# Cross-attention and mixture-of-experts kernel: the end of phase one in another order

## The chip, the cores and the metric

The kernel runs on one core of one Trainium2 chip. The metric is device time in microseconds (us) of one execution; the median of several runs counts. Engines are named as the profile names them: PE (matmuls), PEld (its weight loads), DVE (vector), ACT (scalar), POOL (GpSimd), SP (issues transfers). SPq and POOLq are transfers that SP and POOL issue.

## The reference, cut to what matters

```python
x = x + tanh(g_xattn) * attention(layernorm(x), ctx, ctx)        # 4096 tokens x 512, 16 heads, 128 keys
logits = layernorm(x) @ router_w.T + router_b                    # 16 experts
vals, idx = top_k(logits, 2); gates = softmax(vals)
flat_e = idx.reshape(-1)
pos = cumsum(one_hot(flat_e)) - 1 at flat_e                      # place of the token in its expert's list
kept = pos < 640                                                 # capacity
slot = flat_e * 640 + pos
packed[slot] = layernorm(x)[token]
expert_out = gelu(packed @ w1 + b1) @ w2 + b2                    # 16 experts, 512 -> 2048 -> 512
x = x + tanh(g_ffn) * sum over the token's two slots of expert_out[slot] * gate
```

The place of a token in its expert's list is a running count over all tokens, so the groups of tokens are placed one after the other, and no expert can start before the last token has its slot.

## The kernel before, in words

Phase one works through 8 groups (g = 0 to 7) of 512 tokens, each of 4 tiles (t) of 128 tokens. A group goes through 8 slots (j); in a slot PE makes the scores of one token tile for 8 heads, ACT their exponentials, DVE the reciprocals of the sums, POOL multiplies by them (L640), PE turns the probabilities (turn_probs, L1002) and ACT copies them out (take_pT, L758). The groups are software-pipelined: the table SLOTS and the lists in SIDE set which piece of which earlier group stands in which slot, and each engine's program is written out in that order. There is no scheduler: an engine takes its instructions in the order of the code, and semaphores make it wait.

For a group the pieces are: context (probabilities times values, four chunks c of 128 features, each split into a high part oT_h by ACT and a low part oT_l by DVE), output (12 products for a token tile: 4 chunks x 3 products of high and low parts), residual, layer norm (row statistics, a Newton iteration for the inverse root of 3 rounds, L1409 to L1411, then normalise, L1417), the router (transposed rows, rw_sb products "blocks", ACT copy, products with sum_blocks "logits"), choice of two experts, counts (matmuls over the chosen mask), and "place", five parts t 0 to t 4 on DVE (L1519), which end with the group's slot numbers and gates in the tiles dest and entry. POOL then writes them to the slot table in DRAM by 8 indirect transfers a group (scatter, L631 to L636). Since there is one pair dest and entry, DVE may write the next group's only after POOL has seen the transfers of the group before land (semaphore scattered, then entry_free; L656 to L658). The last group has a pair of its own (last_dest, last_entry).

After slot 7 of group 7 nothing new comes in, and the end of phase one is written out by hand (PE L1168 to L1197, ACT L853 to L865, DVE L1723 to L1749): context chunks 1 to 3, outputs, residuals, layer norm and router of group 7, and the router's rest and the placing of group 6. All 8 banks of PSUM are used there by a fixed table (L439 to L444). POOL first does the last probabilities, adds the output bias to the residual rows (add_bo, L628), then scatters groups 5, 6 and 7. After that it waits for all transfers, loads expert 0's piece of the table, gathers its rows (L684), and PE starts phase two with them (turn_row, L1205). SP stores rows as they come and then loads the first experts' weights (8 transfers of 512 KB, more as buffers come free).

Phase two runs 16 experts: gather, up product, gelu, down product, weighted rows added to the output.

## Time and profile before

| | |
|---|---|
| median of 3 runs | 1962.11 us (1960.97 to 1962.4) |
| profiled execution | 1967.3 us, its span 1965.6 us |
| busy in the span: PE, DVE, ACT, POOL | 94%, 62%, 58%, 25% |
| chain that ended last, by engine | PE 81%, DVE 9%, issue 4%, ACT 2%, POOL 1%, DMA 1% |
| slot 7 of group 7 ends | about 452 us |
| last transfer of the slot table issued | 518.0 us |
| first matmul of phase two | 527.8 us |

Times in the rows are microseconds from the start of the span. The page's averages cover the whole span; the change touches 75 us of it, from about 450 to 528, so the rows are taken from there. In the timeline a row is: start, duration, engine, line, operation, tiles (out<-in), shape, count, and in brackets how long the engine had been idle before it and what released it.

### The profile page before, as it was taken

Reading aid. Unit: us, or ns where it says so; the run is one execution under the profiler, and the core shown is the slowest. Engines: PE = TensorE matmul, PEld = TensorE weight load, DVE = VectorE, ACT = ScalarE, POOL = GpSimd, SP = SyncE. Lnnn points to the kernel's source line nnn. Section 1 sums busy time; section 2 is a strip of 40 time slices with the busy share of each in tenths; the row PEclk is TensorE's granted clock in tenths of the full one; section 3 lists DMA queues with packets and bytes.
Section 4 is the critical chain, followed back from the end, with each engine's and each line's share of the span. In section 5 each row is a group of like instructions: output and inputs, shape, how many; then the busy total and the mean of one; then the engine's idle time right before and its main releaser. Section 6 shows DMA issues by size and latency. Waiting matters only on the chain.

```text
span 1965.6 us, 31177 instructions
## 1 busy us (share of the span) xinstructions
PE 1843.8 (94%) x9682; PEld 1560.4 (79%) x9683; DVE 1224.5 (62%) x3244; ACT 1136.0 (58%) x2439; POOL 488.2 (25%) x351
## 2 busy tenths in 40 slices
PE   7899999997399999999999999999999999999996
PEld 5677777775297889889988988888888888998895
DVE  6578888866266554684486458665655556448643
ACT  4777777774165544674475457665655555448543
POOL 1432555553402030221032011311303031203301
PEclk8899999998599999999999999999999999999998
DMA  6022221112434351453255235544525252426512
GB/s 230 22 86 86 77 83 48 64 65 97 137 132 131 121 145 66 137 162 116 85 169 147 100 84 189 165 114 138 148 102 152 99 144 96 133 81 181 154 64 27
DMA packets 83990, 225.06 MB, mean 114 GB/s; under 512 B 12577, under 2 KB 13217, under 8 KB 83954
## 3 DMA queue, kind: packets, MB, share of 16 engines
q1 hardware_dynamic: 63042, 181.18, 26.2%
q0 software_dynamic: 20912, 43.42, 10.6%
q8 instruction: 20, 0.33, 0.1%
q14 instruction: 16, 0.13, 0.0%
HBM read 184.04 MB, written 40.52 MB: 114 GB/s over the span
## 4 chain that ended last, share of the span: by engine, by line
PE 81%; DVE 9%; issue 4%; ACT 2%; POOL 1%; DMA 1%; DVEq 0%; SPq 0%; POOLq 0%; ACTq 0%
PE banks L940 14%; PE banks L942 14%; PE banks L941 14%; PE banks L1251 10%; PE banks L1252 10%; PE banks L1253 10%; PE banks L1002 2%; PE banks L1205 2%; ACT prob L748 1%; PE banks L1237 1%; PE banks L1236 1%; PE banks L1014 1%; DVE stats L1385 1%; DVE nmax L1448 1%; POOL slot_table L634 1%
## 5 line engine op out<-in xcount | busy, mean ns | idle before, releaser
L1785 DVE TENSOR_TENSOR h_l<-h_f,h_h 128x768 fp32r<-128x768 f32 (+2 forms) x272 | 247.2, 911 | 548.9 <-ACT h_h L896 548.1
L895 ACT ACTIVATE h_f<-banks,b_cur 128x768 f32<-128x768 f32 (+2 forms) x272 | 235.5, 866 | 458.8 <-PE banks L942 458.4
L940 PE MATMUL banks<-xT_h,w_h 128*128 128x384 f32 (+4 forms) x1344 | 445.0, 331 | 8.5 <-issue 6.9
L942 PE MATMUL banks<-xT_h,w_l 128*128 128x384 f32 (+4 forms) x1344 | 443.6, 330 | 0.0
L941 PE MATMUL banks<-xT_l,w_h 128*128 128x384 f32 (+4 forms) x1344 | 443.1, 330 | 0.0
L704 POOL DMA_INDIRECT out_rows<-y_w,tab_cur x80 | 141.1, 1764 | 979.1 <-DVE y_w L1811 964.5
L1251 PE MATMUL banks<-w_h,h_h 128*128 128x512 f32 x896 | 354.9, 396 | 6.3 <-DVE h_l L1785 6.1
L1252 PE MATMUL banks<-w_l,h_h 128*128 128x512 f32 x896 | 351.1, 392 | 0.0
L1253 PE MATMUL banks<-w_h,h_l 128*128 128x512 f32 x896 | 349.9, 391 | 0.0
L940 PEld LDWEIGHTS banks<-xT_h,w_h 128*128 128x128 f32 x1344 | 254.4, 189 | 35.3 <-issue 8.7
L941 PEld LDWEIGHTS banks<-xT_l,w_h 128*128 128x128 f32 x1344 | 254.5, 189 | 16.9
L942 PEld LDWEIGHTS banks<-xT_h,w_l 128*128 128x128 f32 x1344 | 254.6, 189 | 10.4
L885 ACT ACTIVATE w_h<-raw_w 128x512 fp32r<-128x512 f32 x258 | 163.0, 632 | 130.2 <-PE banks L1253 96.8
L896 ACT ACTIVATE h_h<-banks,b_cur 128x768 fp32r<-128x768 f32 (+2 forms) x272 | 233.4, 858 | 0.0
L748 ACT ACTIVATE prob<-banks,nmax 128x128 f32<-128x128 f32 x512 | 180.3, 381 | 45.7 <-DVE nmax L1448 45.2
L1251 PEld LDWEIGHTS banks<-w_h,h_h 128*128 128x128 f32 x896 | 168.7, 188 | 38.0 <-DVE h_l L1785 7.5
L1253 PEld LDWEIGHTS banks<-w_h,h_l 128*128 128x128 f32 x896 | 168.4, 188 | 36.7
L1252 PEld LDWEIGHTS banks<-w_l,h_h 128*128 128x128 f32 x896 | 168.8, 188 | 27.7
L640 POOL TENSOR_TENSOR prob<-prob,rinv 128x1024 f32<-128x1024 f32 x64 | 121.4, 1898 | 250.8 <-DVE rinv L1456 250.8
L1770 DVE TENSOR_TENSOR w_l<-raw_w,w_h 128x512 fp32r<-128x512 f32 x258 | 176.5, 684 | 8.7 <-ACT w_h L885 8.2
L1764 DVE TENSOR_TENSOR w_l<-raw_w,w_h 128x512 fp32r<-128x512 f32 x258 | 176.2, 683 | 0.2 <-ACT w_h L873 0.2
L873 ACT ACTIVATE w_h<-raw_w 128x512 fp32r<-128x512 f32 x258 | 162.6, 630 | 8.4 <-DVEq L1758 8.4
(205 smaller groups left out, 2626.6 us busy)
## 6 DMA issues: line engine op xcount, KB each, us to landing
raw_w<-in_w SPq DMA_DIRECT2D x258, 512.0 KB, 4.1
out_rows<-x SPq DMA_DIRECT2D x33, 256.0 KB, 2.9
x_sb<-in_x SPq DMA_DIRECT2D x8, 1024.0 KB, 6.3
xr<-in_x SPq DMA_DIRECT2D x8, 1024.0 KB, 8.2
xn_rows<-xn SPq DMA_DIRECT2D x28, 256.0 KB, 2.1
b_sb<-in_b SPq DMA_DIRECT2D x16, 256.0 KB, 10.8
xg<-xn_rows,tab_next POOLq DMA_INDIRECT x85, 3.8
xn_rows<-x SPq DMA_DIRECT2D x5, 256.0 KB, 5.8
```

Source lines behind the costliest of these rows:

```text
L748: ins = act.activation(prob[:, j % 2, h, :], psum[:, 2 * (j % 2) + bank, (h % HQ) * KEYS:(h % HQ + 1) * KEYS], ACT.Exp, bias=nmax[:, j % 2 ...
L895: act.activation(h_f[:, u % 2, cols], h_filling(u)[:, cols], ACT.Gelu, bias=bias)
L896: return act.activation(h_h[:, u % 2, cols], h_filling(u)[:, cols], ACT.Gelu, bias=bias)
L940: pe.matmul(dst, ah, bh, start=(i == 0), stop=False)
L941: pe.matmul(dst, ah, bl, start=False, stop=False)
L942: ins = pe.matmul(dst, al, bh, start=False, stop=(i == n - 1))
L1251: pe.matmul(y, hh, wh, start=first, stop=False, skip_group_check=not first)
L1252: pe.matmul(y, hh, wl, start=False, stop=False, skip_group_check=not first)
L1253: ins = pe.matmul(y, hl, wh, start=False, stop=True, skip_group_check=not first)
L1764: dve.tensor_tensor(w1_l[:, n], raw1[:, r, n * D:(n + 1) * D].rearrange("p (c n) -> p c n", c=DC), f32(w1_h[:, n]), ALU.subtract).then_inc ...
L1770: dve.tensor_tensor(w2_l[:, n], raw2[:, r, n * D:(n + 1) * D], f32(w2_h[:, n]), ALU.subtract).then_inc(w2_split, 1)
L1785: return dve.tensor_tensor(h_l[:, u % 2, cols], h_f[:, u % 2, cols], f32(h_h[:, u % 2, cols]), ALU.subtract)
```

## The change

It changes what happens between slot 7 of group 7 and the first expert, in five parts.

1. PE: the outputs were made in two halves per token tile (chunks 0 and 1, then chunks 2 and 3). Now chunk 0 is made for all four tiles as soon as possible, chunk 1 for tiles 0 and 1, and then the last probabilities are turned; the router blocks of group 6 stand behind the turning, and chunk 1 of tiles 2 and 3 and the logits of group 6 behind context chunks 2 and 3. The count matmuls of group 6 move behind all outputs.
2. PE and ACT: the router products of group 7 are made per token tile of 128 columns instead of once for 512.
3. DVE: parts t 3 and t 4 of placing group 5 are taken out of slot 7 of group 7 (`hold`) and stand behind the layer norm of group 6 (t 3) and behind context chunk 1 (t 4). The reciprocals for the last probabilities stand ahead of context chunk 1. The counts of group 6 and all five parts of its placing now stand behind the layer norm of group 7.
4. POOL: the bias is added in two halves, the first between the last two softmax multiplications, the second after the last.
5. Group 6 now uses last_dest and last_entry, group 7 dest and entry; so POOL no longer waits for the landing of group 6's transfers ahead of group 7's. The two updates of tok_f and trash_f after group 7's placing are left out.

```diff
-        X2T_BANK = {(G - 2, 2): 4, (G - 2, 3): 5, (G - 1, 0): 4, (G - 1, 1): 5, (G - 1, 2): 6, (G - 1, 3): 7}
+        X2T_BANK = {(G - 2, 2): 4, (G - 2, 3): 5, (G - 1, 0): 4, (G - 1, 1): 6, (G - 1, 2): 7, (G - 1, 3): 0}
...
@@ POOL, step
-                        add_bo(g - 1)
+                        if isinstance(g, int) and g == G:
+                            add_bo(g - 1, TPG // 2, TPG)
+                        else:
+                            add_bo(g - 1)
+                    if j == NHALF - 1 and isinstance(g, int) and g == G - 1:
+                        add_bo(g, 0, TPG // 2)
                     if 1 <= j < 1 + TPG and w.has(3):
-                        scatter(g - 3, j - 1)
-                    if j == 6 and w.has(3):
+                        if isinstance(g, int) and g == G + 1:
+                            scatter(g - 3, j - 1, last_dest, last_entry)
+                        else:
+                            scatter(g - 3, j - 1)
+                    if j == 6 and w.has(3) and not (isinstance(g, int) and g == G + 1):
                         pool.wait_ge(scattered, (g - 2) * (16 * 2 * TPG))
                         pool.sem_inc(entry_free, 1)
...
@@ ACT, the end
+            def last_blocks(t):
+                act.wait_ge(end_blocks_filled, t + 2)
+                act.activation(lgT[:, t * P:(t + 1) * P], psum[:, LAST_BLOCK_BANKS[t], 0:P], ACT.Copy)\
+                    .then_inc(end_blocks_drained, 1)
...
@@ PE, the end
             end_context(1)
             turn_probs(G - 1, NHALF - 2)
             end_rows(G - 2, 2)
+            for t in range(2):
+                end_output(t, 0)
+            pe.wait_ge(exp_done, NHALF * G)
+            for t in range(2, TPG):
+                end_output(t, 0)
             pe.wait_ge(end_context_drained, 1)
             end_rows(G - 2, 3)
-            end_output(0, 0)
-            end_output(1, 0)
-            end_blocks(G - 2)
-            pe.wait_ge(exp_done, NHALF * G)
-            end_output(2, 0)
-            end_logits(G - 2)
-            end_output(3, 0)
+            for t in range(2):
+                end_output(t, 1)
             turn_probs(G - 1, NHALF - 1)
+            end_blocks()
             end_context(2)
             end_context(3)
+            end_logits()
+            for t in range(2, TPG):
+                end_output(t, 1)
+            pe.wait_ge(end_context_drained, DC - 1)
+            for t in range(TPG):
+                end_output(t, 2)
+                end_output(t, 3)
             pe.wait_ge(end_logits_drained, 1)
             end_counts(G - 2)
-            pe.wait_ge(end_context_drained, DC - 1)
-            for t in range(TPG):
-                end_output(t, 1)
-            for t in range(TPG):
-                if t == 1:
-                    pe.wait_ge(end_counts_drained, 1)
+            for t in range(3):
                 end_rows(G - 1, t)
             pe.wait_ge(end_output_drained, TPG)
-            end_blocks(G - 1)
-            end_logits(G - 1)
+            last_blocks(0)
+            end_rows(G - 1, 3)
+            last_blocks(1)
+            last_logits(0)
...
@@ DVE, the end
+            w = Work(G - 1)
+            place(w, G - 3, 3)
+            reciprocals(G - 1, NHALF - 1)
             end_context(1)
-            reciprocals(G - 1, NHALF - 1)
-            end_logits(G - 2)
+            place(w, G - 3, 4)
             end_context(2)
             end_context(3)
-            end_counts(G - 2)
-            place(None, G - 2, 0)
-            place(None, G - 2, 1)
+            end_logits(G - 2)
...
-            for part in range(2, 5):
-                place(None, G - 2, part)
+            end_counts(G - 2)
+            for part in range(5):
+                place(None, G - 2, part, last_dest, last_entry)
             end_logits(G - 1)
             end_counts(G - 1)
             for part in range(5):
-                place(None, G - 1, part, last_dest, last_entry)
+                place(None, G - 1, part)
```

In the new code `end_output(t, c)` makes the three products of one chunk, where before `end_output(t, part)` made six, those of two chunks.

PE, from the last scores on; L1145 are the transposed rows of group 6, L1135 to L1137 the outputs, L1151 the blocks, L1002 the turned probabilities. Before:

```order
L1145 MATMUL banks<-ident,xn 128x128 [waits xn2_ready,end_context_drained]
...
L1135 MATMUL banks<-wo_h,oT_h 128x512
...
L1151 MATMUL banks<-x2T,rw_sb 32x512 [waits end_rows_drained]
...
L1135 MATMUL banks<-wo_h,oT_h 128x512 [waits exp_done]
...
L1158 MATMUL banks<-sum_blocks,x2T 128x16 [waits end_blocks_drained]
...
L1002 MATMUL banks<-ident,prob 128x128 [waits pT_taken,prob_ready]
```

The same place after the change, where L1162 are the rows, L1152 to L1154 the outputs, L1168 the blocks and L1020 the turned probabilities:

```order
L1162 MATMUL banks<-ident,xn 128x128 [waits xn2_ready]
...
L1152 MATMUL banks<-wo_h,oT_h 128x512
...
L1152 MATMUL banks<-wo_h,oT_h 128x512 [waits exp_done]
...
L1162 MATMUL banks<-ident,xn 128x128 [waits xn2_ready,end_context_drained]
...
L1152 MATMUL banks<-wo_h,oT_h 128x512
...
L1020 MATMUL banks<-ident,prob 128x128 [waits pT_taken,prob_ready]
```

Twelve output products (chunk 0 of four tiles) now stand ahead of the second set of rows instead of behind it, six (chunk 1 of two tiles) between it and the turning, and blocks and logits have moved behind the turning.

POOL, from the softmax multiplication of slot 6 on; L640 (L642) is that multiplication, L628 (L629) the bias, L634 (L636) the scatter. Before:

```order
L640 TENSOR_TENSOR prob<-prob,rinv 128x1024 [waits scattered,rinv_ready]
L640 TENSOR_TENSOR prob<-prob,rinv 128x1024 [waits rinv_ready]
L628 TENSOR_TENSOR xr<-xr,bo_sb 128x2048 [waits xr_loaded]
L634 DMA slot_table<-entry,dest 19072x2 [waits entry_ready]
```

After:

```order
L642 TENSOR_TENSOR prob<-prob,rinv 128x1024 [waits scattered,rinv_ready]
L629 TENSOR_TENSOR xr<-xr,bo_sb 128x1024 [waits xr_loaded]
L642 TENSOR_TENSOR prob<-prob,rinv 128x1024 [waits rinv_ready]
L629 TENSOR_TENSOR xr<-xr,bo_sb 128x1024 [waits xr_loaded]
L636 DMA slot_table<-entry,dest 19072x2 [waits entry_ready]
```

Half of the bias sum has moved into the stretch in which DVE finishes the layer norm of group 6.

DVE in that stretch; L1411 (L1455) ends the Newton iteration, L1417 (L1461) normalises, L1546 to L1553 (L1590 to L1597) are part t 3. Before:

```order
L1411 SCALAR_TENSOR_TENSOR x_rstd<-newton,x_rstd 128x2 [waits dve_step]
L1546 TENSOR_SCALAR den<-gexp 128x4 [waits gexp_done,dve_step]
...
L1553 TENSOR_TENSOR den<-gk 128x4 [waits dve_step]
L1417 TENSOR_SCALAR xn<-x,x_mean_var,x_rstd 128x512 [waits dve_step,xn2_stored0,work_filled1]
L1417 TENSOR_SCALAR xn<-x,x_mean_var,x_rstd 128x512 [waits dve_step,xn2_stored1,work_filled0]
L1556 TENSOR_SCALAR den<-den 128x4 [waits dve_step]
```

After:

```order
L1455 SCALAR_TENSOR_TENSOR x_rstd<-newton,x_rstd 128x2 [waits dve_step]
L1461 TENSOR_SCALAR xn<-x,x_mean_var,x_rstd 128x512 [waits dve_step,xn2_stored0,work_filled1]
L1461 TENSOR_SCALAR xn<-x,x_mean_var,x_rstd 128x512 [waits dve_step,xn2_stored1,work_filled0]
L1590 TENSOR_SCALAR den<-gexp 128x4 [waits gexp_done,dve_step]
...
L1597 TENSOR_TENSOR den<-gk 128x4 [waits dve_step]
L1500 RECIPROCAL rinv<-prob_sums 128x8 [waits exp_done]
L1751 TENSOR_TENSOR oT_l<-banks,oT_h 128x512 [waits o_hi]
L1600 TENSOR_SCALAR den<-den 128x4 [waits dve_step]
```

The normalised rows of group 6 now come ahead of part t 3, and the reciprocals and the low part of context chunk 1 ahead of part t 4.

## Rows read from the trace of the kernel before

**Rows 1.** Chain that ended last, 430 to 560 us: start, duration, what.
```profile
500.43 7.48 DMA slot_table<-entry,dest
...
517.98 2.12 DMA slot_table<-last_entry,last_dest
```

**Rows 2.** Timeline of POOL.
```profile
441.10 1.89 POOL L640 TENSOR_TENSOR prob<-prob,rinv 128x1024 f32<-128x1024 f32 x1 [1.32 <-DVE rinv L1456]
...
451.56 1.90 POOL L640 TENSOR_TENSOR prob<-prob,rinv 128x1024 f32<-128x1024 f32 x1 [2.96 <-DVE rinv L1456]
458.99 1.90 POOL L640 TENSOR_TENSOR prob<-prob,rinv 128x1024 f32<-128x1024 f32 x1 [5.54 <-DVE rinv L1456]
460.85 4.56 POOL L628 TENSOR_TENSOR xr<-xr,bo_sb 128x2048 f32<-128x2048 f32 x1
...
491.52 0.96 POOL L634 DMA_INDIRECT slot_table<-entry,dest  x1 [16.03 <-DVE trash_f L1569]
...
500.43 0.97 POOL L634 DMA_INDIRECT slot_table<-entry,dest  x1 [0.31 <-issue]
508.81 1.23 POOL L634 DMA_INDIRECT slot_table<-last_entry,last_dest  x1 [7.41 <-DMA slot_table<-entry,dest]
...
517.98 0.97 POOL L634 DMA_INDIRECT slot_table<-last_entry,last_dest  x1 [0.30 <-issue]
```

**Rows 3.** Timeline of PE.
```profile
456.50 0.66 PE L1145 MATMUL banks<-ident,xn 128*128 128x128 f32 x4 [1.71 <-DVE xn L1417]
...
459.62 0.77 PE L1135 MATMUL banks<-wo_h,oT_h 128*128 128x512 f32 x1
...
464.94 1.07 PE L1151 MATMUL banks<-x2T,rw_sb 128*32 128x512 f32 x8
465.94 0.50 PE L1135 MATMUL banks<-wo_h,oT_h 128*128 128x512 f32 x1
...
467.44 0.96 PE L1158 MATMUL banks<-sum_blocks,x2T 128*128 128x16 f32 x8
...
469.73 1.03 PE L1002 MATMUL banks<-ident,prob 128*128 128x128 f32 x8
471.88 1.93 PE L1127 MATMUL banks<-probT,v_cur 128*32 128x512 f32 x16 [1.11 <-ACT probT L758]
...
475.25 0.50 PE L1135 MATMUL banks<-wo_h,oT_h 128*128 128x512 f32 x1 [0.85 <-DVE oT_l L1701]
```

**Rows 4.** Timeline of DVE.
```profile
442.24 0.77 DVE L1409 TENSOR_TENSOR newton<-x_rstd 128x2 f32<-128x2 f32 x1
...
453.05 0.43 DVE L1409 TENSOR_TENSOR newton<-x_rstd 128x2 f32<-128x2 f32 x1
...
454.48 0.17 DVE L1546 TENSOR_SCALAR den<-gexp 128x4 f32<-128x4 f32 x1
...
455.90 1.00 DVE L1417 TENSOR_SCALAR xn<-x,x_mean_var,x_rstd 128x512 f32<-128x512 f32 x2
...
477.20 0.74 DVE L1720 SCALAR_TENSOR_TENSOR xr<-banks,tanh_gx,xr 128x512 f32<-128x512 f32 x1
...
487.81 0.16 DVE L1538 TENSOR_SCALAR kept<-pk 128x8 f32<-128x8 f32 x1
...
490.55 0.17 DVE L1569 TENSOR_SCALAR trash_f<-trash_f 128x8 f32<-128x8 f32 x1
495.59 0.22 DVE L1707 TENSOR_TENSOR logits<-banks,rb_sb 128x64 f32<-128x64 f32 x1 [4.88 <-PE banks L1158]
...
499.41 0.29 DVE L1715 COPY counts<-banks 128x128 f32<-128x128 f32 x1 [1.20 <-PE banks L1166]
...
504.38 0.16 DVE L1569 TENSOR_SCALAR trash_f<-trash_f 128x8 f32<-128x8 f32 x1
```

**Rows 5.** Windows: us, busy of PE, PEld, DVE, ACT, POOL, PEclk, DMA.
```profile
457.00:465.00 8.00, 6.29 (x22) 4.59 (x24) 1.80 (x11) 1.55 (x3) 6.01 (x2) 0.57 0.17 66
```

**Rows 6.** DMA issues from 514 to 515 us: tiles, count, us to landing.
```profile
slot_table<-last_entry,last_dest POOLq DMA_INDIRECT x1, 2.6
```

More of the change, by code:

```diff
@@ L668, in _ @@
             for t in range(TPG):
-                scatter(G - 1, t, last_dest, last_entry)
+                scatter(G - 1, t)
             pool.wait_ge(scattered, G * (16 * 2 * TPG))
@@ L861, in _ @@
             end_gate(G - 2)
-            for t in range(TPG):
+            for t in range(3):
                 end_rows(G - 1, t)
-            end_blocks(G - 1)
+            last_blocks(0)
+            end_rows(G - 1, 3)
+            for t in range(1, TPG):
+                last_blocks(t)
             end_gate(G - 1)
@@ L1562, in place @@
                     if to is dest:
-                        dve.wait_ge(entry_free, g + 1)
+                        dve.wait_ge(entry_free, g + 1 if w is not None else G - 1)
                     dve.tensor_copy(to[:], dest_f[:])
@@ L1566, in place @@
                         dve.tensor_copy(what[:, k, :, 0], tok_f[:])
-                    link(dve.tensor_scalar(what[:, :, :, 1].bitcast(F32), gk[:], tgf[:, 0:1], None, ALU.mult))
+                    ins = dve.tensor_scalar(what[:, :, :, 1].bitcast(F32), gk[:], tgf[:, 0:1], None, ALU.mult)
+                    if isinstance(g, int) and g == G - 1:
+                        ins.then_inc(entry_ready, 1)
+                        return
+                    link(ins)
                     dve.tensor_scalar(tok_f[:], tok_f[:], float(GT), None, ALU.add)
@@ L1632, in step @@
                     for name in after_max:
-                        piece(w, g, name)
+                        if not hold or name not in HELD:
+                            piece(w, g, name)
                     for u in after:
@@ L1637, in step @@
                     for name in after_all:
-                        piece(w, g, name)
+                        if not hold or name not in HELD:
+                            piece(w, g, name)
                     if j == 1 and isinstance(g, int) and g == 0:
@@ L1693, in _ @@
             base += links_of(LOOP[0]) * (LOOP[1] - LOOP[0])
-            for g in range(LOOP[1], G):
+            for g in range(LOOP[1], G - 1):
                 step(g, base)
                 base += links_of(g)
-            steps.enter(base)
+            step(G - 1, base, hold=True)
             def end_context(c):
```

79 lines of the change are left out of this document (50 added, 29 removed).

## The prediction

> **What bounds the kernel now.** I read the page first: PE is busy 94% of the span, so 75 us at the end of phase one can matter only if PE stands idle there. It does: its last product of phase one releases DVE's counts at 499.41 [rows 4], and phase two starts at 527.8. So the question is what the first expert waits for. The chain that ended last answers it [rows 1]: in time order it goes through POOL's scatters of group 6, 7.48 us for the last of them to land, the scatters of group 7, 2.12 us to land, then table, gather, PE. The timeline of POOL gives the sizes [rows 2]: eight scatters from 491.52 to 500.43, a start every 1.27 us (8.91 / 7); an idle of 7.41 until 508.81; eight more, the last at 517.98. Ahead of them POOL sat idle 16.03 us for DVE to finish placing group 6. So the end of phase one is a chain of two pieces: PE and DVE up to the placing of group 6, and POOL from there. What follows in phase two is the same program and I let it shift as a whole.
>
> Upstream of the placing, the timelines of PE and DVE [rows 3, 4] show the last probabilities turned at 469.73, the contexts at 471.88, the 24 outputs of chunks 2 and 3 from 475.25, the normalised rows ready at 487.81, the slot numbers of group 6 ready at 490.72 (490.55 + 0.17). POOL takes them up 0.80 later. The windows show why the turning is late: PE's clock averages 0.57 from 457 to 465 [rows 5], that is the 1.2 GHz level for nearly all of it. It fell after PE had idled 1.71 us before 456.50 and had only eight small products between there and 459.62 [rows 3]. Twelve outputs took 5.32 us there (459.62 to 464.94), where six took 1.50 at full clock (465.94 to 467.44).
>
> **Part 1 and 3: the last probabilities turned earlier.** Ahead of the turning now stand one set of rows, 12 outputs, a second set of rows and 6 outputs; blocks and logits are behind it. The first rows need DVE's normalise. Part t 3 no longer stands ahead of it, so it could start at 454.48 instead of 455.90 [rows 4].
>
> But here POOL has a new piece. Half of the bias sum (4.56 / 2 = 2.28 us, [rows 2]) starts when the multiplication of slot 6 ends, at 453.46 (451.56 + 1.90). DVE is then in the Newton iteration, small operations like the one at 454.48, which takes 0.17 us. The two that began while POOL was multiplying took longer and ended with it: 442.24 + 0.77 = 443.01 against POOL's 441.10 + 1.89 = 442.99, and 453.05 + 0.43 = 453.48 against 453.46 [rows 2, 4]. So an operation of this kind doesn't run beside a POOL sum; it waits for its end. In the kernel before no such operation stood beside the bias sum at 460.85. Now the Newton iteration does, and I let it stand still for 2.28 us: 1.00 us of it was left at 453.48, so the normalise starts at 453.48 + 2.28 + 1.00 = 456.8, which is 0.9 later than before instead of 1.4 earlier.
>
> The Trainium skill, page "SBUF — State Buffer", section "Who interferes with whom", says the same as a rule: a DVE instruction with two inputs in SBUF shares a port with GpSimd instructions that read SBUF, and one of them fully blocks until the other is done. By that rule this change's half sum costs what I take; it speaks against the change, and the two rows agree with it. Without the rule and the rows the sum would be the one of the second case below.
>
> PE starts the rows 0.60 after DVE's start (456.50 − 455.90), at 457.4. From there at full clock 0.66 + 3.0 + 0.66 + 1.5 = 5.8 us lead to 463.2; all at half clock 0.8 + 5.32 + 0.8 + 2.66 = 9.6 lead to 467.0 (0.8 for rows at half clock is my estimate between 0.66 and its double). PE now idles for about 2.6 us (from 456.50 − 1.71 = 454.8 to 457.4). Its work behind that is unbroken, and in the trace the clock came back after some microseconds of such work. So I take the middle, 465.1. The other input, the last multiplication, doesn't decide: DVE's reciprocals follow normalise (1.00) and part t 3 (1.42) at 459.2, POOL is done by 461.3. **Gain 4.6 us** (469.73 to 465.1), bounds 2.7 and 6.5. Part t 4 waits on DVE behind POOL's last multiplication and second half sum, to about 465; behind it stand the low parts of chunks 2 and 3, wanted at the turning + 4, and POOL's scatters of group 5, which couldn't start before 465.4 (460.85 + 4.56) before and are done ten microseconds before group 6 comes. It hides.
>
> **From the turning to the 24 outputs.** Before, 5.52 us (469.73 to 475.25). Now the contexts start 2.15 behind the turning, as before (blocks, 1.07, lie under ACT's copy of the probabilities); they take 1.93, the logits of group 6 0.96, six outputs 1.50: 6.54 us. ACT's and DVE's splitting of chunk 3, for which PE waited 0.85, is hidden by these. **Loss 1.0.** The 24 outputs, residuals, statistics and Newton to the last normalise stay as they are, 12.56 us (475.25 to 487.81), since the residuals follow PE tile by tile. The choice of group 6 (499.41 − 1.20 − 495.59 = 2.62 us of DVE, [rows 4]) now stands just ahead of the first residual; it takes the place of counts and parts t 0 and t 1. It ends about 7.4 behind the turning, and the first residual is due at 8.5 (6.54 + 477.20 − 475.25): hidden. If that cover goes, what is over comes on top.
>
> **Placing group 6.** Counts and all five parts now stand behind the normalise: 5.13 us (499.41 to 504.54), and POOL's 0.80 on top, 5.93; before, 487.81 to 491.52, 3.71. **Loss 2.2.**
>
> **POOL's two batches.** Before, 26.46 us from first to last start (491.52 to 517.98). Now 15 starts of 1.27, 19.1. The first scatter of the second batch, beside DVE's splitting of weights, took 1.23 where the others took 0.97; that splitting now falls among running scatters and I give it 0.5. **Gain 6.9.** This asks that group 7's entries are ready when POOL is through group 6's, 5.93 + 8 x 1.27 = 16.1 behind the normalise. Before, they were ready at 16.7 (504.54 − 487.81), and POOL would start at 17.5. The router by tiles (part 2) lets blocks, copies and logits of the early tiles go while the late ones are turned. It has to bring 1.4 of the 7.78 us from 487.81 to 495.59. I take it that it does; bounds 0 and 1.4 loss. Beyond 1.4 it brings nothing: POOL is then the bound. DVE is busy with placing for 5.13 of these 7.78 us in any case.
>
> **Landing.** The last scatter landed in 2.12 us [rows 1], one amid the second weight loads in 2.6 [rows 6]. The second weight loads follow DVE's end of phase one, which moves up less than POOL's last scatter, so the two come nearer to each other. I take 2.6, **loss 0.5**; bounds 2.1 and the 7.48 of the batch under the first loads.
>
> **Sum:** −4.6 + 1.0 + 2.2 − 6.9 + 0.5 = **−7.8 us**. Against the profiled execution, 1967.3 us (span 1965.6 and 1.7 around it), 1959.5; that execution is 5.2 above the median of the runs, and the same difference from 1962.1 gives **1954.3 us**. The unknown terms alone give from −10.2 (turning −1.9, landing −0.5) to +0.4 (turning +1.9, landing +4.9, entries +1.4).
>
> **Rivals.**
> 1. DVE is not held by the half sum, because the sum starts late or the handover between the two lets the small operations pass. Normalise at 454.48, rows at 455.1, PE never idle long, full clock: turning at 455.1 + 5.8 = 460.9, gain 8.8 instead of 4.6. Sum −12.0, 1950.1 us. For it: the bias rows' load must have landed by 453.5, which no row shown proves, and between two POOL operations there is a gap in which something may slip. Against: both waiting operations in the trace ended with POOL's. Chance 0.20.
> 2. The last scatters queue behind the second weight loads as the first batch did behind the first: 7.5 instead of 2.6 to land. Sum −2.9, 1959.2 us; nearly the same if the turning doesn't come earlier at all (−3.2). For it: the wait removed was a wait for these very transfers, which the same DMA engines must still carry. Against: rows 6. Chance 0.13.
> 3. Slower: PE's clock, fallen in the 2.6 us of idle, stays at 1.2 GHz through the outputs. Then the turning is at 467.0 (+1.9), contexts take 1.9 more, logits 1.0, the six outputs 1.2 and the 24 outputs 4.6 (4 x (2.66 − 1.50)): −7.8 + 10.6 = +2.8, 1964.9 us. It decides from where the half clock outlasts the turning long enough to cost 6 us, most of the outputs. For it: one long idle and short ones behind it (waits for the copied probabilities). Against: before, 5 us of unbroken outputs brought it back. Chance 0.05.
>
> The forecast has 0.60; 0.02 is for what I don't see.
>
> **Numbers.** Faster by over 0.2% means over 3.9 us, about what a measurement of this kernel can tell from no change. The forecast lies beyond it for 0.57 of its 0.60, rival 1 wholly, rival 2 for a third: 0.82. Within 0.2%: 0.14, with most of rival 2 and of rival 3. Slower: 0.04. The range reaches from just below rival 1 to rival 2: 1948.5 to 1959.5 us.
>
> **What would show it.** Right: the chain has no landing between the batches; sixteen scatters (and nothing between them) 1.27 apart; placing of group 6 ends 5 us behind the last normalise; the turning at 463 to 467. The stall: an operation of the Newton iteration of over 2 us ending with POOL's half sum; if all stay at 0.16, rival 1. The windows from 457 to 482 give the clock. Wrong: the last scatter landing in over 5 us (rival 2), POOL idle between the batches for DVE (entries late), or a first matmul of phase two less than 4 us earlier.

## The result

| | before | after |
|---|---|---|
| median of 20 runs each | 1962.23 us (1959.47 to 1968.6) | 1959.45 us (1955.67 to 1963.59) |
| ratio, 95% interval | | 0.9983, 0.9976 to 0.999 |
| profiled execution, its span | 1967.3, 1965.6 us | 1961.47, 1959.8 us |

The change saves 2.8 us by the medians (3.3 by the ratio, 1.96 to 4.7 by its interval). The forecast was 7.8 us saved. A second comparison, on another chip (e14 below), gave 0.9977, so 4.5 us.

### The end of phase one in the profile after

The programs are alike up to the scores of slot 7 of group 7. The last of these matmuls starts at 448.06 here and at 451.47 before, so 3.41 us of what the two profiles differ by was there before any changed instruction. In the profiles of the experiments the same matmul starts anywhere from 446.4 to 452.1. I therefore read every later time from it ("behind the last scores"). In the timeline of PE in the kernel before it is this row:

```profile
451.47 0.40 PE L942 MATMUL banks<-kbd_h,qT_l 128*128 128x512 f32 x1
```

Timelines of PE, then DVE, then POOL in the kernel after follow; the first row is the last score, and the others answer to [rows 2 to 4]:

```profile
448.06 0.40 PE L960 MATMUL banks<-kbd_h,qT_l 128*128 128x512 f32 x1
...
453.89 0.66 PE L1162 MATMUL banks<-ident,xn 128*128 128x128 f32 x4 [2.52 <-DVE xn L1461]
...
455.28 0.63 PE L1152 MATMUL banks<-wo_h,oT_h 128*128 128x512 f32 x1
...
459.86 0.40 PE L1152 MATMUL banks<-wo_h,oT_h 128*128 128x512 f32 x1
...
460.56 1.04 PE L1020 MATMUL banks<-ident,prob 128*128 128x128 f32 x8
...
462.71 1.92 PE L1145 MATMUL banks<-probT,v_cur 128*32 128x512 f32 x16
...
466.95 0.39 PE L1152 MATMUL banks<-wo_h,oT_h 128*128 128x512 f32 x1
```

```profile
450.09 2.28 DVE L1454 TENSOR_TENSOR newton<-newton,neg_half_var 128x2 f32<-128x2 f32 x1
...
453.29 1.07 DVE L1461 TENSOR_SCALAR xn<-x,x_mean_var,x_rstd 128x512 f32<-128x512 f32 x2
...
477.55 1.91 DVE L1461 TENSOR_SCALAR x_sb<-xr,x_mean_var,x_rstd 128x512 f32<-128x512 f32 x4
...
493.57 0.36 DVE L1611 TENSOR_SCALAR entry<-gk,tanh_gf 128x8 f32<-128x8 f32 x1
```

```profile
448.15 1.90 POOL L642 TENSOR_TENSOR prob<-prob,rinv 128x1024 f32<-128x1024 f32 x1 [2.96 <-DVE rinv L1500]
450.00 2.35 POOL L629 TENSOR_TENSOR xr<-xr,bo_sb 128x1024 f32<-128x1024 f32 x1
...
485.32 0.97 POOL L636 DMA_INDIRECT slot_table<-last_entry,last_dest  x1 [13.82 <-DVE trash_f L1617]
...
494.26 0.97 POOL L636 DMA_INDIRECT slot_table<-last_entry,last_dest  x1 [0.30 <-DVE entry L1611]
495.54 0.97 POOL L636 DMA_INDIRECT slot_table<-entry,dest  x1 [0.30 <-issue]
...
504.85 0.96 POOL L636 DMA_INDIRECT slot_table<-entry,dest  x1 [0.31 <-issue]
```

The stall is there, an operation of the Newton iteration of 2.28 us that ends with POOL's half sum (450.09 + 2.28 = 452.37, 450.00 + 2.35 = 452.35). PE idled 2.52 us ahead of the rows. About 1 us after it had started again its clock fell to the 1.2 GHz level (an output starts 0.43 us behind the one ahead of it, and 0.23 at full clock), and it came back at about 458.3. The sixteen scatters run through. In the chain, the landing between the two batches of [rows 1] is gone, and that behind the second has grown (start, duration, what):

```profile
504.85 3.74 DMA slot_table<-entry,dest
...
509.27 2.48 DMA tab_next<-slot_table
```

### Where the gain went: the first expert

Phase two's first matmul is at 516.12, before at 527.75: 11.63 earlier, 8.22 of it behind the last scores. But the spans differ by 5.8, not 11.6. The rest is given back in three experts. Timelines of PE at the start of phase two, of before and then of after (the second row of each is the first up product of expert 0):

```profile
533.10 1.09 PE L1205 MATMUL banks<-ident,xg 128*128 128x128 f32 x4 [0.30 <-DMA xg<-xn_rows,tab_next]
535.20 0.68 PE L940 MATMUL banks<-xT_h,w_h 128*128 128x384 f32 x1 [1.01 <-issue]
```

```profile
520.64 2.08 PE L1249 MATMUL banks<-ident,xg 128*128 128x128 f32 x7
526.92 0.68 PE L958 MATMUL banks<-xT_h,w_h 128*128 128x384 f32 x1 [4.21 <-issue]
```

PE stands 4.21 us for "issue", for nothing that the profile shows as a semaphore, where it stood 1.01. The page has it too, in the idle time ahead of this line:

```profile
L958 PE MATMUL banks<-xT_h,w_h 128*128 128x384 f32 (+4 forms) x1344 | 445.7, 332 | 10.9 <-issue 10.4
```

Before, that entry reads 8.5 with 6.9 of issue. The chain that ended last goes through it, behind ACT's and DVE's splitting of the gathered rows (start, duration, what):

```profile
524.08 2.84 issue
526.92 0.68 PE banks L958
```

In the DMA view of after, stretch 523 to 526.5, stands one packet of the queue that carries instructions (packets, MB, share); before, from 530 to 534.9, there is none:

```profile
q8 instruction: 1, 0.02, 1.7%
```

The trace also records the branches of PE's sequencer, which the views leave out. Three compare-and-branch instructions lead to expert 0's piece of code. The last of them took 3.55 us in after and 0.23 us in before, and in both kernels the first product starts 0.4 us after its end.

From expert to expert the starts (first turning of gathered rows) differ between before and after by 11.63, 8.75, 7.34, 5.95 us and from then on by about 6.2. So expert 0 gives back 2.88, expert 1 1.41 and expert 2 1.39. In the last two it is the clock: windows of after, columns as in [rows 5], show 0.57 in expert 1 and expert 2, where PE had just idled 3.4 and 2.8 us for issue; before, the same pauses cost a stretch at 0.57 in expert 1 alone, and shorter.

```profile
601.00:609.00 8.00, 6.31 (x18) 5.65 (x19) 3.00 (x6) 1.92 (x5) 6.58 (x4) 0.57 0.62 125
690.00:694.00 4.00, 3.35 (x11) 3.36 (x12) 2.07 (x4) 0.01 (x1) 3.39 (x3) 0.57 0.59 73
```

### The profile page after: what moved, and what is told of

Same layout as the page of the kernel before. It is cut to its first block, busy times and chain, and to the rows that moved or that the text cites. A ratio compares the mean times of both kernels' runs of the same rounds, so it can differ in the third digit from the quotient of the medians.

```text
span 1959.8 us, 31226 instructions
## 1 busy us (share of the span) xinstructions
PE 1839.4 (94%) x9706; PEld 1559.0 (80%) x9707; DVE 1230.2 (63%) x3242; ACT 1136.9 (58%) x2442; POOL 491.1 (25%) x352
## 4 chain that ended last, share of the span: by engine, by line
PE 80%; DVE 9%; issue 5%; ACT 4%; POOL 1%; DMA 1%; DVEq 0%; SPq 0%; POOLq 0%; ACTq 0%
PE banks L958 14%; PE banks L960 13%; PE banks L959 13%; PE banks L1295 10%; PE banks L1296 10%; PE banks L1297 10%; ACT prob L758 2%; PE banks L1249 2%; PE banks L1020 1%; PE banks L1280 1%; PE banks L1281 1%; PE banks L1032 1%; DVE nmax L1492 1%; DVE stats L1429 1%; POOL slot_table L636 1%
## 5 line engine op out<-in xcount | busy, mean ns | idle before, releaser
L958 PE MATMUL banks<-xT_h,w_h 128*128 128x384 f32 (+4 forms) x1344 | 445.7, 332 | 10.9 <-issue 10.4
L642 POOL TENSOR_TENSOR prob<-prob,rinv 128x1024 f32<-128x1024 f32 x64 | 121.5, 1898 | 245.2 <-DVE rinv L1500 245.2
```

What stands on the lines that cost most here:

```text
L958: pe.matmul(dst, ah, bh, start=(i == 0), stop=False)
```

## The experiments

Theory (placement): PE's code for phase two consists of arms, one piece of code for each number of steps that an expert's rows take, and a branch leads to the arm. The changed end of phase one is longer on PE (12 more router matmuls in the program, 24 more matmul records and 24 more weight loads in the profile), which moves phase two's code in memory, and from its new place the first arm has to be fetched when the branch is taken. Rivals: the stall is chance; it follows from phase two's beginning earlier; it follows from something else in the new order. Beside that, parts 4 and 5 of the change were undone, part 5 was also done alone, and of part 3 the moved placing of group 5 was undone. Parts 1 and 2 have no run of their own.

**e1: the code moved by instructions that only take room.** This kernel and e2, e5, e6, e7 and e8 repeat a wait that is already satisfied, at a place where PE idles; two waits make one instruction.

```diff
             pe.wait_ge(phase1_done, 3)
+            for _ in range(464):
+                pe.wait_ge(phase1_done, 3)
```

 Placement theory: the first product of expert 0 waits about 1.0 us for issue instead of 4.2, as before the change, and the time falls by about 3 us, to 1956.5. Chance theory (how long TensorE waits for issue there, and how long it is at half clock, differs from execution to execution): the stall may be anything from 1 to 4 us and the timed ratio to the changed kernel is 1. Rival, timing: the stall comes from TensorE's arriving 11 us earlier than before, and stays at 4.2 us.

Measured: 1953.42 us, 0.9961 (0.9948 to 0.9974). The stall is gone; expert 0's first product waits for DVE, as it should. The 232 instructions took so long that they released PE only at 516.54, so the start of phase two gained nothing over the changed kernel here (69.9 us behind the last scores, 68.1 there).

```profile
516.54 4.50 PE L1251 MATMUL banks<-ident,xg 128*128 128x128 f32 x20 [31.67 <-issue]
521.84 0.68 PE L958 MATMUL banks<-xT_h,w_h 128*128 128x384 f32 x1 [0.80 <-DVE xT_l L1829]
```

Its queue of instructions carried 21 packets instead of 20. That fits one packet of room but doesn't prove it, since e7 and e8, which both add 128 instructions, carried 19 and 21. Timing as a cause is out: this PE began at 516.54, the changed kernel's at 516.12.

**e2: the kernel before, moved by 24 instructions** (the same edit with `range(48)` in the kernel before).

> The kernel before with 48 satisfied waits (24 instructions) added at the same place, so that phase two's code lies where it lies in the changed kernel, and nothing else changes. Placement theory: the stall ahead of expert 0's first product grows from 1.0 to about 4.2 us, and the time by about 3 us, to 1965. Chance and timing theories: the time stays within 0.5 us of before, and the stall at 1.0 us (timing) or at any value (chance).

Measured: 1962.03 us, 1.0008 (0.9998 to 1.0018); no stall (0.89 us, for DVE). The theory missed here, by its count: I had taken 24 instructions for the 12 matmuls. The page's counts (x9706 against x9682 on PE, and the same 24 more on PEld) say 48.

**e5: the kernel before, moved by 48** (`range(96)`).

> The kernel before with 96 satisfied waits (48 instructions) on TensorE between the end of phase one and the first turning. The changed kernel executes 24 more matmul records and 24 more weight loads than the kernel before ahead of that place, so by the placement theory in its corrected form (the jump to expert 0's arm waits for code where the arm begins two packets of 16 KB past the jump, and not where it begins one past) this kernel has phase two where the changed kernel has it, and expert 0's first product waits about 4 us for issue instead of 1; time +2 to +4 us on before, 1963 to 1966. Rival (the stall comes with something else of the change, such as the sequencer's running ahead through the 24 output products): no wait over 1.1 us there, time as before.

Measured: 1965.99 us, 1.0014 (1.0005 to 1.0023), slower than before by 2.7 us (1.0 to 4.5). The kernel before now has the stall of the changed one, and nothing of the change:

```profile
525.59 2.13 PE L1207 MATMUL banks<-ident,xg 128*128 128x128 f32 x8 [0.38 <-DMA xg<-xn_rows,tab_next]
531.63 0.68 PE L940 MATMUL banks<-xT_h,w_h 128*128 128x384 f32 x1 [3.91 <-issue]
```

**e6 and e7: the changed kernel moved by 64 and by 128** (`range(128)`, `range(256)`).

> The changed kernel with 64 instructions of satisfied waits at the same place. From the jump to expert 0's arm are 355 instructions, 1.39 packets; so the jump should cross two packet bounds for about 100 of each 256 places. The changed kernel stalls and 24 instructions ahead of its place nothing does, so 64 further should still stall: 3.5 to 4.3 us, time as the changed kernel, 1959. Rival (any padding that is executed lets the code be brought in time, or the stall is chance): no stall.

> The same with 128 instructions. Placement theory: beyond the 100 places, so no stall over 1.1 us and a time about 3 to 5 us below the changed kernel, 1954 to 1956. Rival by chance: any stall.

Measured: e6 1960.72 us, 0.9988 (0.998 to 0.9997), stall 4.06. e7 1961.33 us, 0.9981 (0.9969 to 0.9992), stall 3.53. So neither 64 nor 128 instructions executed ahead cure it, which leaves place as the cause in e1. But e7 contradicts my 100 of 256 places: the stall holds over 128 at least. How the fetching decides is not settled.

**e9: expert 0's arm directly behind the branch**, nothing executed in addition.

```diff
-                with pe.If(found <= arms[half - 1]):
-                    choose(e, found, arms[:half])
-                with pe.Else():
-                    choose(e, found, arms[half:])
+                if FIRST_ARM in arms[half:]:
+                    with pe.If(found > arms[half - 1]):
+                        choose(e, found, arms[half:])
+                    with pe.Else():
+                        choose(e, found, arms[:half])
+                else:
...
+            FIRST_ARM = 6
```

> The changed kernel, and in TensorE's phase two the arms (one piece of code for each number of steps an expert's rows take) are laid out so that the one that expert 0 takes (6 steps) begins 6 instructions behind the branch instead of 355; each arm is reached by the same comparisons as before or their opposites, and nothing is executed in addition. Placement theory: no wait of expert 0's first product for issue beyond about 1 us, and a time 3 us below the changed kernel, 1956.5. Rival (the waits of the satisfied-wait kernels changed the stall because they were executed, not because of where the code lies): the stall stays at 4 us.

Measured: 1953.95 us, 0.9946 (0.9928 to 0.9963). No stall, and no packet of instructions beside the branch (the next comes between 526.5 and 527):

```profile
520.31 2.25 PE L1249 MATMUL banks<-ident,xg 128*128 128x128 f32 x8 [0.20 <-DMA xg<-xn_rows,tab_next]
523.01 0.68 PE L958 MATMUL banks<-xT_h,w_h 128*128 128x384 f32 x1 [0.44 <-DVE xT_l L1835]
```

The 7 us to the changed kernel were more than a stall of 4.2 can be, so I repeated it with three others on one chip.

**e13 to e16: the layout without a stall to remove, and the repeats.**

> The kernel before with only TensorE's arms laid out so that the one of expert 0 lies directly behind the branch. In the kernel before that arm's first product waited 1.0 us for issue, so by the placement theory there is next to nothing to gain: 0 to 0.5 us. Rival: laying the arms out anew is worth 3 us or more by itself (the changed kernel with it was 7 us faster than without, where the stall accounts for 3.3): 1958.

> The changed kernel as it is, on the same chip as the kernels beside it: a stall of 3.5 to 4.3 us ahead of expert 0's first product, 68 to 69.4 us from the last scores to the first turning of gathered rows, ratio 0.998 to before.

> The changed kernel with expert 0's arm directly behind the branch, again, to be read against the changed kernel on the same chip. Placement theory with the stall's own size: 3.3 us (0.17%) below it; if the 7 us of the earlier comparison hold, 0.37% below.

> The same with the whole bias sum. Its phase two began 4 us earlier than in the kernel above it, yet it was timed the same. If that was the chance of TensorE's clock in the first experts, it is 3 to 4 us (0.2%) below that kernel here; if the earlier start is really lost behind it, the same time.

Measured: e14 1958.07 us, 0.9977 (0.9967 to 0.9987), stall 3.72; e15 1955.56, 0.9964 (0.9951 to 0.9978), no stall; e16 1952.46, 0.9955 (0.994 to 0.997). e15 is 2.5 us below e14, which fits the stall's own size, and the 7 us were mostly chance. e16 lies 3.1 us below e15 by the medians and 1.8 by the ratios; the intervals overlap, so that the earlier start is kept is likely and not shown by the times. e13 gave 1983.92 us, 1.0086 (1.0049 to 1.0123): five of its eight timed executions took 1984 to 1989 us at a granted clock of 0.969 to 0.973, the other three 1960.2, 1960.9 and 1965.6 at 0.977 to 0.979, and the profiled one is of these. Those three show no gain beyond 2 us, in line with placement; what the slow five are I did not find out.

The branch itself shows the same in all eighteen profiles. In the nine with the stall (after, e4 to e8, e11, e12, e14) the last compare-and-branch ahead of expert 0 took 1.95 to 3.55 us, and a packet of the instruction queue was under way during it. In before, e1, e2 and e3 it took 0.22 to 0.23 us, in the five with the arm directly behind it (e9, e10, e13, e15, e16) under 0.07, and in none of these nine was a packet under way.

**e4: POOL's bias sum whole again.**

```diff
-                        if isinstance(g, int) and g == G:
-                            add_bo(g - 1, TPG // 2, TPG)
-                        else:
-                            add_bo(g - 1)
-                    if j == NHALF - 1 and isinstance(g, int) and g == G - 1:
-                        add_bo(g, 0, TPG // 2)
+                        add_bo(g - 1)
```

> The changed kernel with POOL's sum of the bias for the last group whole again and behind the last normalisation, as before the change. If the stall of 2.28 us that VectorE shows beside the first half of that sum is on the path, the turning of the last probabilities comes up to 2 us earlier, and the whole sum of 4.6 us then stands beside VectorE's reciprocals and choice instead (the second half stalled one operation there by 1.5 to 2.2 us); net gain 0 to 2 us at the start of phase two. Rival: the whole sum delays the context's parts and the choice by as much as it frees, and the residual then waits for it: 0 to +2 us. The program of TensorE is that of the changed kernel, so the stall ahead of expert 0 stays at about 4 us by the placement theory.

Measured: 1955.11 us, 0.9968 (0.9955 to 0.998), phase two 64.03 us behind the last scores. Timelines of DVE and of PE in e4:

```profile
450.08 0.16 DVE L1449 TENSOR_TENSOR newton<-newton,neg_half_var 128x2 f32<-128x2 f32 x1
...
451.17 1.07 DVE L1456 TENSOR_SCALAR xn<-x,x_mean_var,x_rstd 128x512 f32<-128x512 f32 x2
...
455.71 4.30 DVE L1598 TENSOR_TENSOR gk<-gk,den 128x4 f32<-128x4 f32 x1
```

```profile
451.77 0.66 PE L1157 MATMUL banks<-ident,xn 128*128 128x128 f32 x4 [0.40 <-DVE xn L1456]
...
456.86 1.04 PE L1015 MATMUL banks<-ident,prob 128*128 128x128 f32 x8
```

The Newton step takes 0.16 us instead of 2.28, PE idles 0.40 instead of 2.52 and keeps its full clock, and the turning is 8.8 us behind the last scores (8.80 to 8.82 in all four kernels with the whole sum) instead of 10.9 to 12.5. Now another small operation of DVE is held, for 4.30 us, and this costs nothing: it is group 5's placing. Half a bias sum, split to spread the work, held the one chain that mattered, and it cost 3.2 us of turning (12.0 to 8.8 on the mean).

Those 3.2 us have two parts, for the changed kernel's turning takes one of two values. It is at 12.5 in after, e6, e9 and e15, and at 10.9 in e1, e7, e11 and e14, with the same stall of 2.27 or 2.28 us and the same pause of PE, 2.51 or 2.52, in all eight. Windows of after and then of e14, the same program, columns as in [rows 5], and the turning of e14, whose last scores start at 448.15:

```profile
457.00:458.00 1.00, 1.00 (x4) 0.81 (x3) 0.93 (x3) 0.00 (x0) 1.00 (x2) 0.50 0.00 0
457.00:458.00 1.00, 1.00 (x8) 0.85 (x7) 0.93 (x3) 0.12 (x1) 1.00 (x2) 1.00 0.00 0
```

```profile
459.07 1.04 PE L1020 MATMUL banks<-ident,prob 128*128 128x128 f32 x8
```

In the four at 10.9 the clock never left its full level, and the half sum costs 2.1 us, about its own length. In the four at 12.5 the clock fell behind the pause, which costs 1.6 more.

The start of phase two moved by more than the 0 to 2 us that I had expected. The time followed less surely: by the ratios the whole sum gives 2.9 us (e4 against after), 2.6 (e8 against e7), 0.2 (e10 against e9) and 1.8 (e16 against e15), and the intervals of each pair overlap.

**e8 and e10: whole sum with 128 instructions, whole sum with e9's layout.**

> The changed kernel with POOL's bias sum whole behind the last normalisation (as before the change) and the 128 instructions. Of the two alone, the whole bias sum took the changed kernel's 1959.5 to 1955.1 in an earlier run, and moving phase two's code took it to 1953.4. If the two are separate terms, this one comes to about 1950 to 1951; if the whole bias sum was faster by chance of the clock alone, 1953.5.

> The same with POOL's bias sum whole behind the last normalisation. From the last scores to the first turning of gathered rows the changed kernel took 68.1 us and with the whole sum 64.0, so about 3 to 4 us less than the kernel above, and no stall: 1952.5 to 1953.5. If the terms don't add, 1955.

Measured: e8 1958.0 us, 0.9968 (0.9955 to 0.998), with a stall of 2.59 left, as with 128 in e7, so it misses the expected 1950 to 1951 and can't say whether the terms add. e10 1953.76 us, 0.9945 (0.9932 to 0.9958), no stall, phase two 64.86 behind the last scores. Its time is that of e9, though phase two starts 4.5 us earlier behind the last scores than there; its profile shows PE at half clock for about 7 us in each of experts 1 and 2, e9's for about 3 us in expert 2 alone. With e16, the same kernel, it is below both kernels of the comparison.

**e3: the kernel before with part 5 alone.**

```diff
-                        scatter(g - 3, j - 1)
-                    if j == 6 and w.has(3):
+                        if isinstance(g, int) and g == G + 1:
+                            scatter(g - 3, j - 1, last_dest, last_entry)
+                        else:
+                            scatter(g - 3, j - 1)
+                    if j == 6 and w.has(3) and not (isinstance(g, int) and g == G + 1):
...
-                scatter(G - 1, t, last_dest, last_entry)
+                scatter(G - 1, t)
```

> The kernel before with the last part of the change alone: the seventh group's destinations and entries in tiles of their own and no wait for the landing of its scatters. TensorE's program is instruction for instruction that of before. The scatters of the last group then follow at once (the wait was 7.5 us), if their entries are ready: group 7's entries were ready after that wait at the latest, so the start of phase two moves forward by 4 to 7.5 us. Placement theory: all of it reaches the end, 1962.2 - 6 = 1956. Timing theory (phase two, begun earlier, waits longer in its first experts): about 3 us are lost again, 1959.

Measured: 1959.54 us, 0.9991 (0.998 to 1.0001). The expected 4 to 7.5 us at the start of phase two did not come. Of the 7.4 us of wait, 3.97 came back as a wait for group 7's entries, and the landing at the end grew. The turning is at 17.1 here, as in e5 and e13, and against these phase two starts 0.7 to 1.8 us earlier. Timeline of POOL in e3:

```profile
499.59 0.97 POOL L634 DMA_INDIRECT slot_table<-entry,dest  x1 [3.97 <-DVE trash_f L1572]
...
512.91 0.91 POOL L681 DMA_DIRECT2D tab_next<-slot_table  x1 [3.45 <-DMA slot_table<-entry,dest]
```

**e11: the changed kernel with part 5 undone** (the reverse of that edit).

> The changed kernel with the wait for the landing of group 6's scatters back, and the tiles as before. By the prediction's sum this part was worth 6.9 us less 0.5: from the last scores to the first turning 68.1 + 6.4 = 74.5 us, time 1965.5. Rival: once everything before the scatters is earlier, the landing (7.5 us in the kernel before) hides partly behind nothing, for the entries of group 7 are ready 1.6 us before POOL is done with group 6; so the full wait of 7.5 us: 75.5 us. A third: a wait of 2 to 4 us only, if the 7.5 us was the load of the second weights at that moment: 71.

Measured: 1961.03 us, 0.9985 (0.9977 to 0.9994), which is the ratio of the changed kernel. Phase two starts 68.92 us behind the last scores. That lies within the 67.1 to 69.4 of the changed kernel, but this profile is one of those whose clock did not fall, and against the others of that kind (e7, e14) it is 1.2 to 1.8 us late. All three expectations were too high. Timeline of POOL in e11:

```profile
497.16 0.97 POOL L636 DMA_INDIRECT slot_table<-last_entry,last_dest  x1 [4.72 <-DMA slot_table<-entry,dest]
...
508.88 0.91 POOL L685 DMA_DIRECT2D tab_next<-slot_table  x1 [1.83 <-DMA slot_table<-last_entry,last_dest]
```

The wait it has back is 4.72 us, not 7.4, and its last landing holds POOL 1.83 us, where every kernel without the wait shows 3.0 to 4.7. The windows say why the end is longer without it. Of after, and then of e11:

```profile
502.00:506.00 4.00, 0.00 (x0) 0.00 (x0) 0.00 (x0) 0.00 (x0) 2.90 (x3) 0.50 0.83 290
```

```profile
497.00:503.00 6.00, 0.00 (x0) 0.00 (x0) 0.05 (x1) 0.00 (x0) 4.62 (x5) 0.50 0.65 211
503.00:507.00 4.00, 0.00 (x0) 0.00 (x0) 0.00 (x0) 0.00 (x0) 3.09 (x4) 0.50 0.16 13
```

In after the second burst of weights (290 GB/s up to 506) lies on the last scatters, issued by 504.85; in e11 it is over when the last ones go out (13 GB/s from 503 on, the last at 506.08).

**e12: two pieces of group 5's placing back in VectorE's last step.**

```diff
-            step(G - 1, base, hold=True)
+            steps.enter(base)
...
-            w = Work(G - 1)
-            place(w, G - 3, 3)
...
-            place(w, G - 3, 4)
```

> The changed kernel with the last two pieces of group 5's placing back in VectorE's last step, ahead of the last reciprocals, instead of behind them. They are some 2 us of small operations. If VectorE is what the turning of the last probabilities waits for, the turning comes 1 to 2 us later and with it phase two, time +1 to +2; if VectorE stands in the stall beside POOL's half bias sum anyway, the order of its pieces changes nothing there: 0.

Measured: 1962.51 us, 0.9989 (0.998 to 0.9999). The stall of 2.29 us is there as before, and yet the normalise comes at 454.85 instead of 453.29, 1.3 us later behind the last scores; group 6's first scatter is 1.4 later. Stall and pieces add. The time is 1.2 us above the changed kernel's by the ratios, within the noise.

The main times of all profiles, in us behind the last scores (ranges over the profiles of kernels that have the part in question alike; POOL's wait is the idle ahead of the table's load):

| | turning | group 6's first scatter | table's load | wait ahead of it | first turning of phase two |
|---|---|---|---|---|---|
| before, e2, e5, e13 | 17.0 to 18.3 | 38.8 to 40.1 | 66.9 to 69.3 | 1.8 to 1.9 | 73.7 to 76.3 |
| e3 | 17.1 | 38.9 | 66.1 | 3.5 | 73.0 |
| after, e6, e7, e9, e14, e15 | 10.9 to 12.5 | 35.7 to 37.3 | 60.2 to 62.4 | 3.5 to 4.7 | 67.1 to 69.4 |
| e11 | 10.9 | 35.8 | 62.1 | 1.8 | 68.9 |
| whole bias sum: e4, e8, e10, e16 | 8.8 | 33.5 to 33.6 | 57.2 to 58.7 | 3.1 to 4.7 | 64.0 to 65.6 |

Expert 0 took 75.5 to 78.2 us in the nine profiles with the stall (mean 77.3) and 72.4 to 75.1 in the nine without (mean 73.9). Experts 1 and 2 together took 198.8 to 205.2 us, and 202.4 and 202.3 on the mean of the two sets: what they gave back in the pair of profiles was chance, and so is most of the scatter between runs.

## Why the prediction was wrong

**The step that failed** is the last sentence of the first part: "What follows in phase two is the same program and I let it shift as a whole." It is the same program in another place in memory, and with the fetch of expert 0's arm it gives back about 3 us. This is shown by e5, which has the stall without the change, and by e9 and e15, which have the change without the stall. The mean start of phase two moved by 6.6 us (74.9 to 68.3 over the two rows of the table above); less some 2.6 (e5's expert 0, 77.3, against 74.7 on the mean of before, e2, e3 and e13) that is 4.0, between the two measurements of 2.8 and 4.5.

**The sum up to phase two** came out as 8.2 in the pair of profiles, where I had 7.8, and row for row the terms look right:

| term | forecast | in the pair of profiles |
|---|---|---|
| last probabilities turned | −4.6 | −5.76 (18.26 to 12.50) |
| turning to the 24 outputs | 6.54 | 6.39 (460.56 to 466.95) |
| 24 outputs to the last normalise | 12.56 | 12.51 |
| placing group 6, with POOL's start | 5.93 | 5.86 (479.46 to 485.32) |
| two batches, first to last start | 19.6 | 19.53 |
| last landing | 2.6 | 3.74 |

That agreement is in part luck. e11 has parts 1 to 4 without part 5, and its phase two starts 6.0 us ahead of the mean of before (68.9 against 74.9); my terms for these parts came to 1.4. Part 5 then adds 1.2 to 1.8 us, and my terms for it came to 6.4. The two errors nearly cancel. Much of the difference is the wait itself, which parts 1 to 4 alone shorten: it is 5.7 to 7.4 us in before, e2, e5 and e13, and 4.72 in e11.

- *Turning.* The stall is as forecast, 2.28 us for 2.28. The gain was larger than forecast since PE was already back at full clock before the second rows, while I had taken the middle between the two clocks; and the profile of before was the latest of its kind (18.3 of 17.0 to 18.3). Whether the clock fell differs from execution to execution: it fell in four of eight profiles.
- The Trainium skill, page "SBUF — State Buffer", section "Who interferes with whom", was the rule behind the stall, and e4 bears it out: with no POOL operation there, the step takes 0.16 us, and where the sum stands instead, another DVE operation with two inputs in SBUF, on four columns, takes 4.30.
- *What I took from it was too kind.* I costed the stall and never asked for the price of part 4 as a whole. Undoing it moves phase two 3.3 us forward on the mean (68.3 to 65.0).
- *Group 7's entries* were ready at 493.93, 1.6 us before POOL was through. In e3, which has none of parts 1 to 4, POOL waited 3.97 us for them; which of the parts brings them in time no run separates.
- *The wait.* In the pair the two batches are shorter by the forecast 7 us. But e11 shows that part 5 is worth 1 to 2 us: with the part undone the wait is 4.72, and its last landing is shorter by 1.2 to 2.9. At the same start of group 6's scatters (35.7: e1, e7, e14) the table's load is 1.3 to 2.7 us earlier without the wait, where I had 6.4 for the batches and the landing together. The 7.41 in [rows 2] was the longest of four such waits, belonged to scatters under the first weight loads at that moment, and was no price that a removed wait would pay out.
- *Landing.* Forecast 2.6 for the right reason, the second weights coming nearer to the last scatter. I took it for one that brushes them; the last scatters lie under their end.

**The rivals.** Rival 1 (no stall) didn't happen; e4 shows what it would have brought. Rival 2 had the mechanism of the landing and too much of it. Rival 3 (half clock through the outputs) didn't happen: the clock returned at about 458.3. That phase two itself might give time back was in none of them.

## What to carry to other kernels

When a change makes an engine's program longer or shorter ahead of a branch, look at the "issue" idle of the first instruction behind the branch and at the instruction queue's packets: phase two can be "the same program" and still not shift as a whole. Put the first arm that will be taken directly behind the branch. A wait's length in a trace is no price for its removal: ask what would be awaited next, and undo the part alone before crediting it. And keep POOL's vector work away from DVE's small operations on the critical chain, since PE idles for as long as they are held, and in half of the profiles here its clock fell behind that pause as well.

## What the runs showed of the hardware

- The first product behind a branch waited 2.6 to 4.2 us in nine profiles, with the branch itself at 1.95 to 3.55 us and an instruction packet under way. Moving the code by 48 instructions turned it on, by 24 it did not (e5, e2). One packet of 16 KB of instructions came for every 104 to 145 matmul records with their weight loads in the straight parts of phase one in before.
- Waits that are satisfied already cost PE about 0.11 us for an instruction that holds two of them: in e1, DVE begins phase two's splitting at 491.94, so the barrier was open by then, and PE came out of the 232 instructions at 516.54.
- Not only operations with two inputs in SBUF are held beside POOL. In after, this one has one input, and ends with POOL's multiplication of two (455.68 + 1.90 = 457.58); its like takes 0.17 us in [rows 4] (454.48). Timeline of DVE in after:

```profile
456.07 1.53 DVE L1600 TENSOR_SCALAR den<-den 128x4 f32<-128x4 f32 x1
```

- Experts 1 and 2 show the same kind of stall, 2.8 to 4.2 us, in every profile but for expert 2 in e7; no layout here removed both.
- PE's clock: a pause of some 3 us for issue in experts 1 and 2 was followed by about 3 us at the 1.2 GHz level, by about 7, or by none. The same program shows different ones from execution to execution (e10 about 7 us in both experts, e16 about 3 in expert 1 and none in expert 2), which makes several us of scatter. At the end of phase one a pause of 2.5 us was followed by a fall in four profiles of eight.
- The landing of the last scatters, read as POOL's idle: 1.8 to 1.9 us in five profiles where the batch before had been awaited, 3.0 to 4.7 in thirteen where it had not.
